# Queries built transposed by pairs of heads, and softmax row sums from a 65th mixing column

### Which function is being tuned?

```python
q = rmsnorm(xn @ q_a_w.T, q_a_ln_w) @ q_b_w.T        # 16 heads of 128 + 64
kv_a = xn @ kv_a_w.T
c_kv, k_rope = kv_a[..., :64], kv_a[..., 64:]
kv = rmsnorm(c_kv, kv_a_ln_w) @ kv_b_w.T             # k_nope, v
q_rope = q_rope * cos + rotate_half(q_rope) * sin    # k_rope alike
scores = einsum('bhqd,bhkd->bhqk', [q_nope, q_rope], [k_nope, k_rope]) * 192 ** -0.5
attn = softmax(where(causal, scores, min))
s = einsum('bhqk,bhkd->bhqd', attn, v) ... @ o_w.T
```

### Which lines change?

Queries are now computed with features on partitions: for each pair of heads one bank holds the 2 x 64 rope rows and another the 2 x 64 latent ("nope") rows, over all 512 tokens. ScalarE copies the rope rows out; four transfers write a copy with the rope halves swapped; GpSimd multiplies both by transposed cos and sin tables and adds them into `qt`. ScalarE and VectorE split `qt` into halves. The second head of a pair has its rope and latent rows in the other order, so the keys are transposed in both orders. In mixing, the high latents carry a 65th column of 1/P_SCALE, which gives the row sums; the exponential no longer accumulates, and VectorE takes the reciprocal from the mixing bank. The front part makes the two tables and the first two pairs, and its eight rotations move from VectorE to GpSimd. The diff, cut:

```diff
...
 LAG_Q = 2
+ROPE_STEP, NOPE_STEP, LAG_ROTATE, LAG_ADD = -18, -10, 3, 1
+QUERY_H, QUERY_L = (-5, -5), (-4, -4)
...
 OUT_SCALE = 0.5 / (P_SCALE * C_SCALE)
+LW = KV_LORA + 1
...
-    engine.tensor_tensor(keys[:, t % 2, KV_LORA:], turn[:, t % 2, 0, :], turn[:, t % 2, 1, :],
+    engine.tensor_tensor(keys[:, t % 2, KV_LORA:HW], turn[:, 0, :], turn[:, 1, :],
                          ALU.add).then_inc(keep["s_keys_normed"], 1)
...
-def rotate(engine, keep, copied, done, g, t):
-    tok, q_turn = keep["q_tok"][:, g % 2, t, :, KV_LORA:], keep["q_turn"]
...
+def swap_rope_rows(sp, keep, copied, n):
+    sp.wait_ge(*copied)
+    half = ROPE // 2
+    for first in range(0, P, ROPE):
+        for a, b in ((first, first + half), (first + half, first)):
+            sp.dma_start(keep["rope_swap"][a:a + half, n % 2, :], keep["rope_rows"][b:b + half, n % 2, :]) \
+                .then_inc(keep["s_swapped"][n % 2], 16)
+def rotate(engine, keep, n):
+    rows, swap = keep["rope_rows"][:, n % 2, :], keep["rope_swap"][:, n % 2, :]
+    engine.wait_ge(keep["s_swapped"][n % 2], 4 * 16 * (n // 2 + 1))
+    engine.tensor_tensor(rows, rows, keep["cos_turned"][:, :], ALU.mult)
+    engine.tensor_tensor(swap, swap, keep["sin_turned"][:, :], ALU.mult).then_inc(keep["s_query_products"], 1)
+def add_rotated(engine, keep, copied, n):
+    rows, swap, qt = keep["rope_rows"][:, n % 2, :], keep["rope_swap"][:, n % 2, :], keep["qt"]
     engine.wait_ge(*copied)
-    engine.wait_ge(keep["s_queries_turned"], done + 1)
-    engine.tensor_tensor(q_turn[:, 0], tok, keep["cos"][:, t, :].unsqueeze(1).to_broadcast([P, GH, ROPE]), ALU.mult)
-    engine.tensor_tensor(q_turn[:, 1].rearrange("p h (a f) -> p h a f", a=2),
-                         tok.rearrange("p h (a f) -> p h a f", a=2)[:, :, ::-1, :],
-                         keep["sin"][:, t, :].rearrange("p (a f) -> p a f", a=2).unsqueeze(1)
-                         .to_broadcast([P, GH, 2, ROPE // 2]), ALU.mult).then_inc(keep["s_query_products"], 1)
-    engine.wait_ge(keep["s_query_products"], done + 1)
-    engine.tensor_tensor(tok, q_turn[:, 0], q_turn[:, 1], ALU.add).then_inc(keep["s_queries_turned"], 1)
+    engine.wait_ge(keep["s_query_products"], n + 1)
+    engine.tensor_tensor(qt[KV_LORA:, n % 2, 0, :], rows[KV_LORA:], swap[KV_LORA:], ALU.add)         .then_inc(keep["s_first_turned"], 1)
+    engine.wait_ge(keep["s_first_turned"], n + 1)
+    engine.tensor_tensor(qt[0:ROPE, n % 2, 1, :], rows[0:ROPE], swap[0:ROPE], ALU.add).then_inc(keep["s_queries_turned"], 1)
+    engine.wait_ge(keep["s_queries_turned"], n + 1)
+def query_hi(act, keep, n, hh):
+    act.wait_ge(keep["s_queries_turned"], n + 1)
+    act.copy(keep["qt_h"][:, n % 2, hh, :], keep["qt"][:, n % 2, hh, P:]).then_inc(keep["s_queries_hi_made"], 1)
+def query_lo(dve, keep, n, hh):
+    dve.wait_ge(keep["s_queries_hi_made"], 2 * n + hh + 1)
+    dve.tensor_tensor(keep["qt_l"][:, n % 2, hh, :], keep["qt"][:, n % 2, hh, P:], fp(keep["qt_h"][:, n % 2, hh, :]),
+                      ALU.subtract).then_inc(keep["s_queries_split"], 1)
...
     pe.transpose(ps[:, P:2 * P], q_lat[:, t % 2, P:], ident[:, :])
-    return pe.transpose(ps[:, 2 * P:3 * P], keep["keys"][:, t % 2, :], ident[:, :])
...
-def queries(pe, keep, ps, g, t):
-    rows, cols = slice(t * P, (t + 1) * P), slice(g * GW, (g + 1) * GW)
-    wq_h, wq_l, qlt_h, qlt_l = (keep[n] for n in ("wq_h", "wq_l", "qlt_h", "qlt_l"))
-    pairs = ((qlt_h[:, 0, rows], wq_h[:, 0, cols]), (qlt_h[:, 0, rows], wq_l[:, 0, cols]),
-             (qlt_l[:, rows], wq_h[:, 0, cols]),
-             (qlt_h[:, 1, rows], wq_h[:, 1, cols]), (qlt_h[:, 1, rows], wq_l[:, 1, cols]))
-    for i, (a, w) in enumerate(pairs):
-        ins = pe.matmul(ps[:, :], a, w, start=(i == 0), stop=(i == len(pairs) - 1))
-    return ins
-def query_turns(pe, keep, ps, g, j):
-    for t in range(TILES):
-        ins = pe.transpose(ps[:, t * P:(t + 1) * P], keep["q_tok"][:, g % 2, t, j, :], keep["ident"][:, :])
+    pe.transpose(ps[:, 2 * P:3 * P], keep["keys"][:, t % 2, 0:HW], ident[:, :])
+    return pe.transpose(ps[:, 3 * P:4 * P], keep["keys"][:, t % 2, KV_LORA:], ident[:, :])
+def queries(pe, keep, ps, b, j, which):
+    cols = slice((2 * j + which) * P, (2 * j + which + 1) * P)
+    wq_h, wq_l = keep["wq_h"], keep["wq_l"]
+    qlt_h, qlt_l = keep["qlt_h"][:, b % 2], keep["qlt_l"][:, b % 2, :]
+    pairs = ((wq_h[:, 0, cols], qlt_h[:, 0, :]), (wq_l[:, 0, cols], qlt_h[:, 0, :]), (wq_h[:, 0, cols], qlt_l),
+             (wq_h[:, 1, cols], qlt_h[:, 1, :]), (wq_l[:, 1, cols], qlt_h[:, 1, :]))
+    for i, (w, a) in enumerate(pairs):
+        ins = pe.matmul(ps[:, :], w, a, start=(i == 0), stop=(i == len(pairs) - 1))
     return ins
...
-def copy_query_turns(act, keep, ps, g, j):
-    act.copy(keep["qt_f"][:, g % 2, j, :], ps[:, 0:P])
-    return act.copy(keep["qt_h"][:, g % 2, j, :], ps[:, P:])
+        act.copy(keep["keyt_f"][:, b % 2, :, :], keys)
+    return act.copy(keep["keyt_h"][:, b % 2, :, cols], keys)
+def copy_rope(act, keep, ps, n):
+    return act.copy(keep["rope_rows"][:, n % 2, :], ps[:, :])
+def copy_nope(act, keep, ps, n):
+    act.copy(keep["qt"][0:KV_LORA, n % 2, 0, :], ps[0:KV_LORA, :])
+    return act.copy(keep["qt"][ROPE:, n % 2, 1, :], ps[ROPE:, :])
...
-    BY_SCALAR = ("latent", "query")
+    BY_SCALAR = ("latent", "rope", "nope")
...
-        for g in range(GROUPS):
-            window = UNITS * b + TILES * GH * g
-            if TILES * GH * 2 <= window or b > 0 or g > 1:
-                timed += [(window - 2 * TILES * GH + 4 * t + 2, ("query", b, (g, t))) for t in range(TILES)]
-            if b > 0 or g > 0:
-                timed += [(window - TILES * GH + 4 * j + 3, ("queryT", b, (g, j))) for j in range(GH)]
+        for j in range(PAIRS):
+            if b > 0 or j > 1:
+                first = UNITS * b + 2 * TILES * j
+                timed += [(max(first + ROPE_STEP, 0), ("rope", b, j)), (first + NOPE_STEP, ("nope", b, j))]
...
+    def head_of(s, steps):
+        for hh, first in enumerate(steps):
+            n, rest = divmod(s - hh * TILES - first, 2 * TILES)
+            if rest == 0 and 1 <= n < BATCH * PAIRS:
+                return n, hh
+        return None
...
+        def swap(n):
+            if n < BATCH * PAIRS:
+                swap_rope_rows(sp, keep, (s_work_hi, number["rope", n // PAIRS, n % PAIRS] + 1), n)
...
                     sp.dma_start_transpose(turned[:, h % 4, 0:SPAN, :], split[:, h % 2, 0, :]) \
                         .then_inc(s_hi_turned[h % 2], 16)
+                    if n % 2 == 0:
+                        swap(n // 2 + 3)
                     sp.wait_ge(s_lo, 4 + 2 * (n + 1))
                     sp.dma_start_transpose(turned[:, h % 4, SPAN:2 * SPAN, :], split[:, h % 2, 1, :]) \
                         .then_inc(s_lo_turned[h % 2], 16)
...
+            for lag, of in ((LAG_ROTATE, "rope"), (LAG_ADD, "nope")):
+                for n in at_step[s - lag] if s >= lag else []:
+                    kind, b, at = jobs[n]
+                    if kind == of == "rope":
+                        rotate(pool, keep, PAIRS * b + at)
+                    elif kind == of:
+                        add_rotated(pool, keep, (s_work_hi, n + 1), PAIRS * b + at)
...
-                elif kind == "query":
-                    rotate(pool, keep, (s_work_hi, n + 1), queries_before(b, at[0]) + at[1], *at)
...
+                pool.wait_ge(s_result, 2 * (b - 1) + half + 1)
...
-            elif kind == "query":
-                g, t = at
-                ins = act.copy(q_tok[:, g % 2, t, :, :], ps[:, :].rearrange("p (h f) -> p h f", h=GH))
-            elif kind == "queryT":
-                ins = copy_query_turns(act, keep, ps, *at)
+            elif kind == "rope":
+                pair = PAIRS * b + at
+                act.wait_ge(keep["s_queries_turned"], pair - 1)
+                ins = copy_rope(act, keep, ps, pair)
+            elif kind == "nope":
+                pair = PAIRS * b + at
+                act.wait_ge(keep["s_queries_split"], 2 * (pair - 1))
+                act.wait_ge(s_scores, TILES * (2 * (pair - 2) + 1) + 1)
+                ins = copy_nope(act, keep, ps, pair)
...
-                act.activation(span, span, ACT.Exp, scale=-1.0, bias=neg_max[:, t:t + 1],
-                               accum_out=sums[:, h % 2, t:t + 1]).then_inc(s_probs, 1)
+                act.activation(span, span, ACT.Exp, scale=-1.0, bias=neg_max[:, t:t + 1]).then_inc(s_probs, 1)
             for n in at_step[s]:
                 take(n)
+            if head_of(s, QUERY_H):
+                n, hh = head_of(s, QUERY_H)
+                if n >= 2:
+                    act.wait_ge(s_scores, TILES * (2 * (n - 2) + hh + 1))
+                query_hi(act, keep, n, hh)
...
-            elif kind == "queryT":
-                ins = low_query_turns(dve, keep, ps, *at)
...
                         b, t = jobs[n][1:]
                         scale_queries(dve, keep, TILES * b + t, t)
```

(90 more changed lines are left out.)

102 lines of the change are left out of this document (52 added, 50 removed).

### Where does the old version spend its time?

The page is one execution under the profiler, slowest core; times in us unless marked ns, Lnnn a source line. Parts: engine busy times, 40 slices in busy tenths (PEclk is TensorE's granted clock), DMA queues, the critical chain, the costliest instruction groups (busy, mean ns, idle before and its releaser), DMA issues.

```text
span 979.9 us, 26289 instructions
## 1 busy us (share of the span) xinstructions
PE 947.9 (97%) x9099; PEld 850.9 (87%) x9099; DVE 857.3 (87%) x2301; ACT 776.6 (79%) x2209; POOL 558.5 (57%) x760
## 2 busy tenths in 40 slices
PE   5999999999999999999999999999999999999987
PEld 4888888988898989898889888998989898889876
DVE  5979787686889998999998999899989989999996
ACT  3445455553999889998998898999989998999884
POOL 4324343720785488559746965796589459845500
PEclk9999999999999999999999999999999999999999
DMA  9586863500867858876897578667867886877784
GB/s 314 186 259 197 241 212 129 157 22 9 159 115 145 177 104 153 159 149 110 160 162 144 114 147 180 123 130 147 182 111 141 153 160 112 155 120 146 130 168 100
DMA packets 400531, 146.55 MB, mean 150 GB/s; under 512 B 342672, under 2 KB 394768, under 8 KB 400400
## 3 DMA queue, kind: packets, MB, share of 16 engines
q1 hardware_dynamic: 399488, 144.49, 69.3%
q10 hardware_dynamic: 912, 0.39, 0.1%
HBM read 45.48 MB, written 16.78 MB: 64 GB/s over the span
## 4 chain that ended last, share of the span: by engine, by line
PE 86%; DVE 8%; ACT 3%; issue 2%; DMA 1%; DVEq 0%; POOL 0%; SPq 0%; POOLq 0%
PE bank L262 23%; PE bank L288 14%; PE bank L1351 10%; PE bank L926 8%; PE bank L909 8%; PE bank L1331 8%; PE bank L294 5%; PE bank L1312 3%; DVE split L1241 2%; DVE probs L1209 2%; PE bank L1297 2%; ACT probs L1161 1%; PE bank L833 1%; DMA x_in<-in_L_attn_hidden_states 1%; PE bank L850 1%
## 5 line engine op out<-in xcount | busy, mean ns | idle before, releaser
L1161 ACT ACTIVATE probs<-probs,neg_max 128x128 f32<-128x128 f32 (+3 forms) x512 | 292.3, 571 | 24.6 <-DVE neg_max L1209 22.4
L1209 DVE CUSTOM_DVE_ANT_0 probs<-bank,mask 128x128 f32<-128x128 f32 (+3 forms) x512 | 248.6, 486 | 58.4 <-PE bank L262 50.0
L1241 DVE SCALAR_TENSOR_TENSOR split<-probs,split 128x768 f16<-128x768 f32 x252 | 248.8, 987 | 0.0
L251 POOL TENSOR_TENSOR q_turn<-q_tok,cos 128x256 f32<-128x256 f32 x120 | 110.8, 923 | 183.1 <-ACT q_tok L1141 179.6
L1170 ACT ACTIVATE split<-probs 128x768 f16<-128x768 f32 x252 | 187.3, 743 | 0.0
L262 PE MATMUL bank<-keyt_h,qt_h 128*128 128x256 f32 (+2 forms) x384 | 146.5, 381 | 12.0 <-DVE neg_max L1209 9.1
L1351 PE MATMUL bank<-lat,turned 128*128 128x64 f16 x3840 | 133.8, 193 | 0.5 <-issue 0.5
L711 ACT ACTIVATE gelu<-bank,b1t 128x512 f32<-128x512 f32 x64 | 44.3, 692 | 112.1 <-PE bank L909 109.8
L257 POOL TENSOR_TENSOR q_tok<-q_turn 128x256 f32<-128x256 f32 x120 | 126.6, 1055 | 9.4
L262 PE MATMUL bank<-keyt_h,qt_l 128*128 128x256 f32 (+2 forms) x384 | 129.4, 337 | 0.0
L262 PE MATMUL bank<-keyt_l,qt_h 128*128 128x256 f32 (+2 forms) x384 | 129.2, 337 | 0.0
(11 more groups left out here) (145 smaller groups left out, 2478.9 us busy)
## 6 DMA issues: line engine op xcount, KB each, us to landing
w_in<-in_L_ffn_w SPq DMA_DIRECT2D x16, 1024.0 KB, 6.3
xs<-xt_scratch SPq DMA_DIRECT2D x28, 256.0 KB, 3.3
x_in<-in_L_attn_hidden_states SPq DMA_DIRECT2D x8, 512.0 KB, 5.0
z_scratch<-z SPq DMA_DIRECT2D x16, 256.0 KB, 3.4
gate<-z_scratch SPq DMA_DIRECT2D x16, 256.0 KB, 3.2
aside<-in_L_attn_hidden_states SPq DMA_DIRECT2D x16, 256.0 KB, 3.3
out<-gate SPq DMA_DIRECT2D x16, 256.0 KB, 2.6
turned<-split SPq DMA_TRANSPOSE x252, 3.5
```

The lines of the kernel that those rows point to most:

```text
L251: engine.tensor_tensor(q_turn[:, 0], tok, keep["cos"][:, t, :].unsqueeze(1).to_broadcast([P, GH, ROPE]), ALU.mult)
L1161: act.activation(span, span, ACT.Exp, scale=-1.0, bias=neg_max[:, t:t + 1], accum_out=sums[:, h % 2, t:t + 1]).then_inc(s_probs, 1)
L1209: dve.tensor_tensor_reduce(out=probs[:, h % 2, home(t)], in0=score_bank[s % 2][:, 0:N], in1=mask[:, SEQ - N:SEQ], scale=-SCALE, scalar=-NE ...
L1241: dve.scalar_tensor_tensor(split[:, h % 2, 1, cols], probs[:, h % 2, cols], P_SCALE, split[:, h % 2, 0, cols], ALU.mult, ALU.subtract).the ...
```

### How long did it take before?

| what | value |
|---|---|
| median of 3 runs | 982.32 us |
| the profiled execution | 981.66 us, span 979.9 us |
| busy, share of the span | PE 97%, DVE 87%, ACT 79%, POOL 57% |
| chain that ended last, by engine | PE 86%, DVE 8%, ACT 3%, issue 2%, DMA 1% |
| TensorE clock granted | 0.999 of full |
| queue of transposes and loads (SyncE) | 69.3% of 16 DMA engines' span |
| a DMA transpose, issue to landing | 3.5 us median, x252 |

### What happened to the run time?

The edit cost 15.5% of the run time.

The changed kernel took 1,131.45 us (median of 4 runs, 1,129.49 to 1,145.88), the kernel before 982.42 us beside it: a ratio of 1.1547 (95% interval 1.1452 to 1.1643), 149 us slower. The profiled execution has a span of 1,128.6 us. The front part is not where the time went: VectorE starts the first row maximum at 242.65 us before and at 243.3 us after. All of the loss lies in the 512 steps.

The account below looks back on a forecast made before the run. TensorE, busy 99 of 100 us in the attention steps, was taken to set the pace: about 50 us saved less about 4 us given back made 936 us, plus 9 us for turns with VectorE 945 us, range 931 to 964.

Parts of the forecast that it names:

- TensorE sets the pace, so 46 us off it come off the time: 512 attention steps: query transposes leave TensorE, about 50 us, about 4 us given back; TensorE alone would bring 936 us.
- GpSimd's work stays about equal and lies off the path: Query rotation on GpSimd: four operations of the 1.29 us kind for each of 64 pairs, about equal work, off the path.
- VectorE loses nothing: VectorE in the 512 attention steps: none of its work goes away; it was busy 91 to 92 of 100 us.
- The reciprocal, with a wait, behind the mixing; 9 us for turns: VectorE's 171 ns reciprocal waits before the product; at 97% of TensorE's shortened window both take turns holding up, 9 us.
- The strongest way to a slower end: swaps between the two transposes: Four swap transfers queued between a head's transposes: 1 us stall per pair gives about 1,000 us; slower in all 0.08.

### Why was the prediction wrong?

The forecast was 945 us, the time 1,131.45 us: wrong in direction and by 186 us. The main cause is that the rotation on GpSimd, done anew on whole 512-column rows and feeding a split that VectorE now reads from two tiles in SBUF, collides with VectorE. With the rotation cut to 8 columns the kernel took 1,052.6 us, 79 us less; with fills of nearly the rotation's undisturbed duration, which read nothing, in its place 1,070.1 us, so up to 61 of the 79 us are the collision. Some of this the kernel before paid as well, since its rotation also ran on GpSimd; an estimate is at most 32 us, TensorE's whole idle time there. The second cause is ten query products of 2.3 us at one step; with the rope products moved by three steps the kernel took 1,088.9 us, 43 us less. Both together gave 1,002.7 us: 129 us less, of a loss of 149 us. What holds the rest is not shown.

- *TensorE sets the pace, so 46 us off it come off the time.* This was the step that failed first. Before the change TensorE was busy 99 of 100 us. Its fillers, five query products or four transposes, stood in two of every four steps between the scores, and there they covered VectorE's slower steps; this is read from the order of the steps and was not tried by itself. With two score banks neither engine can run far ahead. Take the fillers away in some steps and heap them in another, and TensorE waits for VectorE in the first while VectorE waits for scores in the second. In the changed kernel the first product of a score waited 114.9 us for row maxima, 9.1 us before; VectorE waited 76.6 us for scores, and 8.9 us with the ten products apart. Even with both causes undone and the row sums taken back to the exponential (994.8 us) the work that was saved showed as idle time, 93.0 busy us of 100, and not as a shorter kernel.
- *GpSimd's work stays about equal and lies off the path.* Its size was off, 6.2 us a pair instead of 5.2 (four operations of 1,359 to 1,699 ns, not 1,288), and the place was wrong: without most of the rotation the kernel was 79 us faster. The splits on ScalarE and VectorE wait for its sums, and its root for the norm of the latents, for which VectorE waits, stands behind a rotation, which alone cost 20 us (1,111.8 us with the scaling of the latents four steps later).
- *VectorE loses nothing.* Its busy time grew by 85 us. The split of the queries went from 553 to 967 ns, 128 times, 53 us of the rise from 857.3 to 942.1 us. The diff showed it: the subtraction that read a bank and a tile now reads two tiles in SBUF. In the trace of the changed kernel the split took 0.55 us with GpSimd idle and 1.31 us beside a GpSimd sum. With fills that read nothing it was 565 ns on the mean.
- *The reciprocal, with a wait, behind the mixing; 9 us for turns.* The right thing to fear, in the wrong size and for the wrong reason. Moved alone on the kernel before, the reciprocal cost 6 us; with the 65th column and without the accumulator reads, 18 us (1,000.75 us). ScalarE's 103.3 us of accumulator reads less bought no time there. In the changed kernel the sums hide behind the slower steps: with 64 columns and the old sums it took 1,125.9 us, 6 us less, where single runs lay between 1,119 and 1,132 us.
- *The strongest way to a slower end: swaps between the two transposes.* It was given 1,000 us, and was not what happened. Swap transfers make GpSimd wait 113.7 us, mostly off the path; in the kernel with the other costs undone (994.8 us) the weight loads of the mixing wait 26.3 us and the queue's issues stand in the chain, so they may hold part of the last 12 us. ScalarE, busy 93 of 100 us in that kernel, is the other candidate. This stays open.
- *The clock* was left out. The granted clock of TensorE, whose levels are 2.4 and 1.2 GHz, fell from 0.999 to 0.958 on the mean of the span, in a kernel in which TensorE idled for 155 us (32 us before), and was 0.992 with both causes undone. Idle time alone does not give it: with the products apart TensorE idled for 150 us and the clock was 0.988. The same 8,627 products of TensorE were busy for 973.5 us in the changed kernel and for 924.4 us with both causes undone; so up to 49 us, an estimate, came by way of the clock. They are part of the gains above and not a further cause.

### What carries over to other kernels?

Where TensorE and VectorE hand two banks back and forth, work between the hand-overs is filler: before counting its removal as time, lay the steps of the period side by side (here 8) and see which step each job falls into after the change, modulo the period. And when an operand moves from a bank to SBUF, look for GpSimd operations that read two tiles in the same stretch: the same subtraction took 0.55 or 1.31 us.

### What was not expected of the hardware?

- GpSimd fills of 128x512 and 64x512 f32 (521 to 530 ns each), put in place of the rotation, did not slow VectorE's two-tile operations (565 ns on the mean, 0.55 us undisturbed); GpSimd's products and sums on the same tiles did (967 ns). The product itself grew too, from about 1.29 us to a mean of 1,699 ns for L277.
- Four swap transfers of 64 KB each land in 2.0 us, but SyncE's queue was occupied for 2.4 us by issuing them, by 0.68 us for one load of 256 KB and by 1.3 to 1.4 us for a transpose of a head's probabilities: its time went by the number of plain transfers, not by their bytes.
